# A recommendation tower: SyncE left with the row loads alone, ScalarE given the other transfers, and the drains of the last block shared

## The chip, the core and the metric

The kernel runs on one core of a Trainium2 chip. Each time is device microseconds from launch to end; the kernel before took 384.65 us (median of three runs, 384.38 to 385.39).

## The reference

The inputs are a dense array of 2048 samples x 128, 26 row numbers per sample, 26 tables of rows of 128 floats, and three weight matrices. In numpy terms:

```python
e = stack([tbl_f[ids[:, f]] for f in range(26)], axis=1)        # 2048 x 26 x 128
c = concatenate([e, dense[:, None, :]], axis=1)                 # 27 features of 128
z = einsum('bfd,bgd->bfg', c, c)[:, triu_i, triu_j]             # 351 dot products a sample
h = relu(concatenate([z, dense], 1) @ W_top1 + b_top1)          # 479 -> 512
h = relu(h @ W_top2 + b_top2)                                   # 512 -> 256
y = h @ W_top3                                                  # 256 -> 1
```

## The kernel before

The 2048 samples are 16 tiles of 128, taken in 8 superblocks `s` of two tiles `t`. A feature reaches the array `features` (feature dimension on the partitions) in one of three ways.

Eight small tables (`ONEHOT`) are looked up by matmuls: VectorE builds one-hot columns (`build`, L950) from row numbers that stand on every partition (`ids_all`), and TensorE multiplies them with the table's high and low halves (`lookup_part`, L471). For superblocks 1 to 7 the numbers are spread from a DRAM copy, `ids_dram`, over 125 partitions, in two halves of four tables (`spread_ids`, L350 to L356): one DMA where the two tiles lie in order in the ring of three feature slots, two DMAs of 256-byte pieces where they do not.

The other 18 tables are gathered by GpSimd, one indirect DMA for each table and tile (`gather`, L424), into `rows[:, t, ...]`. A gather for (s, t) may start once the rows of (s-1, t) are drained. For five of the sixteen tiles (`BY_ROW_TILES`) table 9 is left out of this and loaded by SyncE: `load_rows` reads 16 row addresses into SyncE's registers with one load (L375), and issues 16 DMAs of 512 bytes, one for each sample (L380). There are two buffers of such rows, so tile n waits until tile n-2 is drained.

The dense rows come by a DMA of their own, two for each superblock. `rows_fill` (L516) transposes groups of up to four features through three PSUM banks, and ScalarE drains each bank into `features` (`drain_rows`; all copies of ScalarE bear L766). The groups are [12..15], [17..20], [21..24], [25, dense], [0, 3, 6, 9], [4]; the last two need the last gathers of a tile.

Then eight steps of `gram` (L545) compute the dot products, ScalarE drains each (four copies of 27 partitions), with the next superblock's lookups between the steps; VectorE transposes and packs them (`pack`), and TensorE runs the two layers (`layer1`, `layer2`) of the block before. All engines have their order written out by hand, and wait on semaphores.

SyncE's order before is: the eight tables and two dense tiles; the store of `ids_dram`; half a spread for superblock 1; 28 pieces of W_top1 and its bias (L362, L363); the other half; the dense part `w1d` (L365); and then for every tile from (1, 0) on: wait until tile (s-1, t) is drained, dense rows, three batches of 16 rows, and half a spread of superblock s+1. W_top2 and the head's weights (L393 to L395) follow tile (1, 1)'s dense rows, after a wait for `w1z_lo_ready`, which VectorE sends in superblock 0 after ScalarE's `high_w1z`.

The last block has no lookups left to run beside its gram steps. In its second tile ScalarE drains gram steps 0, 2, 4, 6 and VectorE 1, 3, 5, 7, through four banks; `tile_layer2` (L626, L630) of the first tile uses one of these banks and so waits for all drains; `pack_last` packs in three pieces, and `last_z_fill`, `last_layer1` and `tile_layer2` follow. `tile_layer3` adds the bias (L1049) and takes the product with W_top3 (L1051).

Of the kernel before, what the change touches and what calls it, by code (L numbers as in the profile page):

```python
# [22 lines left out]
def dlrm_tower(nc, dense, ids, tables, w1, b1, w2, b2, w3, out):  # L23
    fp32, f32r = mybir.dt.float32, mybir.dt.float32r
    fp16, i32, u8 = mybir.dt.float16, mybir.dt.int32, mybir.dt.uint8
    ALU = mybir.AluOpType
# [35 lines left out]
    ROW_BATCH, ROW_BYTES = 16, 4 * D  # L62
    BY_ROW, BY_ROW_TILES = 9, [(2, 1), (3, 1), (5, 0), (6, 0), (7, 0)]
    BATCHES = [3] * 13 + [1]
# [55 lines left out]
    QG = QUADS // GP  # L120
    GW, GC = 3 * FP + F, F - 1
# [15 lines left out]
    with ctx:  # L137
# [79 lines left out]
        tile_h2p = [fillp[0][:, 0:N2], fillp[1][:, 0:N2]]  # L217
# [77 lines left out]

        def last_tile(s, t):
            return s * 2 + t == TILES - 1
# [25 lines left out]
        @block.sync  # L323
        def _(sp):
            ids_v = ids.rearrange("(p t) f -> p t f", t=TILES)

            sp.dma_start(gather_ids[:, :, :], ids_v).then_inc(gather_ids_loaded, 16)

            def load_dense(t, tile):
                sp.dma_start(rows[:, t, DENSE_SLOT, :], dense_v[:, tile, :]).then_inc(dense_loaded[t], 16)  # L330

            for k, f in enumerate(ONEHOT):
                rows_v = tables[f].rearrange("(p k) d -> p k d", k=CH)
                if k == ROWS_PLACES:
                    sp.wait_ge(pads_zeroed[2], 1)
                elif k == NO - 1:
                    sp.wait_ge(grams_zeroed, 1)
                    sp.wait_ge(ones_made, 2)
                sp.dma_start(table_raw[k][0:RS], rows_v[0:RS]).then_inc(table_loaded[k], 16)
                sp.dma_start(table_raw[k][RS:RP], rows_v[RS:RP]).then_inc(table_loaded[k], 16)  # L340
                if k < 2:
                    load_dense(k, k)

            sp.wait_ge(ids_ready, 1)
            sp.dma_start(ids_dram, ids_rows[0:SUPER * NT, :]).then_inc(ids_stored, 16)
            sp.wait_ge(ids_stored, 16)

            def spread_ids(u, half):

                sp.wait_ge(onehot_built, ((u - 1) * NO + (half + 1) * HALF) * 2)  # L350
                row = ids_dram[u * NT + half * HALF:u * NT + (half + 1) * HALF, :]
                if first_tile(u % RING) == 0:
                    sp.dma_start(ids_half_of(half), bass.AP(row.tensor, row.offset, [[0, RP], [SB, HALF], [1, SB]])).then_inc(ids_spread[half], 16)
                else:
                    for t in range(2):
                        sp.dma_start(ids_half_of(half)[:, :, (1 - t) * P:(2 - t) * P],  # L356
                                     bass.AP(row.tensor, row.offset + t * P, [[0, RP], [SB, HALF], [1, P]])).then_inc(ids_spread[half], 16)

            spread_ids(1, 0)
            sp.wait_ge(w1z_zeroed, 2)  # L360
            for c, at, row, n in W1Z_RUNS:
                sp.dma_start(w1z_raw[c][at:at + n, :], w1[row:row + n, :]).then_inc(w1z_loaded, 16)  # L362
            sp.dma_start(w1z_raw[0][ZK:ZK + 1, :], b1.unsqueeze(0)).then_inc(w1z_loaded, 16)  # L363
            spread_ids(1, 1)
# [18 lines left out]
            batches = iter(range(len(BY_ROW_TILES) * (P // ROW_BATCH)))  # L383
            by_row_bytes = tables[BY_ROW].rearrange("v d -> (v d)").bitcast(u8)
            sp.wait_ge(row_ids_ready, 1)
            for s in range(1, SUPER):
                for t in range(2):

                    wait_drained(sp, s - 1, ROWT[t][-1])
                    load_dense(t, s * 2 + t)  # L390
                    if s == 1 and t == 1:
                        sp.wait_ge(w1z_lo_ready, ZC)
                        sp.dma_start(w2_raw, w2.rearrange("(c p) n -> p c n", p=P)).then_inc(w2_loaded, 16)  # L393
                        sp.dma_start(w3_rows, bass.AP(w3.tensor, w3.offset, [[0, P], [1, N2]])).then_inc(head_loaded, 16)
                        sp.dma_start(b2_rows, bass.AP(b2.tensor, b2.offset, [[0, P], [1, N2]])).then_inc(head_loaded, 16)  # L395
                    for batch in itertools.islice(batches, BATCHES[2 * (s - 1) + t]):
                        load_rows(batch)
                    if s < SUPER - 1:
                        spread_ids(s + 1, t)
            assert next(batches, None) is None  # L400
# [39 lines left out]
        def _(pe):  # L440
# [178 lines left out]
            def tile_layer2(t, half):  # L619
                if t == 0 and half == 0:  # L620
                    pe.wait_ge(gram_drained_dve, GP // 2)
                    pe.wait_ge(gram_drained, (TILES - 1) * GP + GP // 2)
                pe.wait_ge(tile_h1_ready, t * 2 + half + 1)
                for c in (2 * half, 2 * half + 1):
                    for w in (w2_hi, w2_lo):
                        pe.matmul(tile_h2p[t], h1[:, c, t * P:(t + 1) * P], w[:, c, :],  # L626
                                  start=(c == 0 and w is w2_hi), stop=False)
# [4 lines left out]
                if half == 1:  # L632
                    last.then_inc(tile_h2_filled, 1)

# [12 lines left out]
            def superblock(s, phase):  # L647
# [21 lines left out]
                if not ahead:  # L669
# [21 lines left out]
                    rows_fill(s, 1, 4)  # L691
                    rows_fill(s, 1, 5)
                    first_tile_layer1(2)
# [3 lines left out]
                    tile_layer2(0, 0)  # L697
                    last_z_fill(0)
                    tile_layer2(0, 1)
# [14 lines left out]
                rows_fill(s, 1, 2)  # L714
                if mlp:
                    layer2(s - 1, 0, 1)
                rows_fill(s, 1, 3)
                if mlp:
                    layer2(s - 1, 1, 0)
                rows_fill(s, 1, 4)  # L720
# [43 lines left out]
        def _(act):  # L764
# [23 lines left out]
            def drain_gram(s, t, g):  # L788
# [4 lines left out]
                for j in range(4):  # L793
# [60 lines left out]

            def superblock(s, phase):
# [11 lines left out]
                drain_grams(s, 0, range(GP))  # L867
                if ahead:
                    drain_lookup(s + 1, after, 0)
                    drain_lookup(s + 1, after, 1)  # L870
                for g in range(4):
                    drain_rows(s, phase, 1, g)
# [6 lines left out]
                if ahead:  # L879
                    high_z(s, 0)  # L880
                    drain_grams(s, 1, range(0, 6))
# [3 lines left out]
                else:  # L885
                    drain_grams(s, 1, range(0, GP, 2))
                    tile_relu1(0, 1)
                    for c in range(ZC):
# [15 lines left out]
            for k in range(NO):  # L904
# [5 lines left out]
                if k in (3, 5):  # L910

                    drain_lookup(0, 0, k // 2 - 1)
            drain_lookup(0, 0, NL - 2)
            for g in range(len(GROUPS)):
# [12 lines left out]
        def _(dve):  # L927
# [54 lines left out]
            def pack_last():  # L982
                dve.wait_ge(gram_drained, (TILES - 1) * GP + GP // 2)
                dve.wait_ge(gram_drained_dve, GP // 2)
# [53 lines left out]
            def drain_gram(g):  # L1038
                dve.wait_ge(gram_filled, (TILES - 1) * GP + g + 1)
                for j in range(4):  # L1040
# [5 lines left out]
            def tile_layer3(t):  # L1046
                dve.wait_ge(y_ready, SUPER - 1 + t)
                dve.wait_ge(tile_h2_filled, t + 1)  # L1048
                dve.tensor_tensor(tile_h2p[t], tile_h2p[t], b2_rows, ALU.add).then_inc(tile_h2_ready, 1)  # L1049
                dve.wait_ge(tile_h2_ready, t + 1)  # L1050
# [3 lines left out]
            def superblock(s):  # L1054
# [3 lines left out]
                if not ahead:  # L1058
# [6 lines left out]
                    for g in range(1, GP, 2):  # L1065
                        drain_gram(g)
                    tile_low_h1(0, 1)
# [94 lines left out]
```

## Time and profile before

| | us |
|---|---|
| median of the runs | 384.65 |
| profiled execution, its own time | 385.44 |
| its span | 383.3 |
| TensorE busy | 362.7 (95%) |
| GpSimd busy | 273.1 (71%) |
| VectorE busy | 253.6 (66%) |
| ScalarE busy | 237.1 (62%) |

The span is the time from the first to the last instruction of one execution; the profiled execution's own time is 2.1 us more. A busy share counts the recorded work of an engine and leaves out its issue of DMAs. So SyncE has no share at all, and GpSimd's share leaves out the gap after each gather. The mean granted clock of TensorE is 0.987 of full speed.

### The profile page before, as it was taken

The numbers are of one execution on the slowest core, as the hardware profiler recorded it, in microseconds if no ns is written. First come the engines' busy times: TensorE is split into PE (matmuls) and PEld (weight loads), VectorE is DVE, ScalarE is ACT, GpSimd is POOL, SyncE is SP. The second block draws the span as 40 slices with busy tenths as digits, with TensorE's granted clock in tenths as the row PEclk, the third lists the DMA queues.
The fourth block names the chain that finished last, engine by engine and source line by source line (L and its number), as shares of the span: only waits on it lengthen the run. The fifth ranks groups of instructions, "written<-read, shape, count | busy, mean of one in ns | idle before, by whom it ended". The sixth has DMA issues, their size and how long they took to land. (4 is left out here: it accounts for less than half of the span.)

```text
span 383.3 us, 10086 instructions
## 1 busy us (share of the span) xinstructions
PE 362.7 (95%) x3018; PEld 350.9 (92%) x3018; DVE 253.6 (66%) x1263; ACT 237.1 (62%) x697; POOL 273.1 (71%) x290
## 2 busy tenths in 40 slices
PE   5899989999998999999999999999999999999886
PEld 4878979999997999989999999989998999989786
DVE  7799867667776567657685667666684567751345
ACT  4455578766765566655667566656757557666551
POOL 5777777777777777777777777777777777777600
PEclk9599999999999999999999999999999999999999
DMA  7974522513231322313232322213141322211100
GB/s 201 237 167 130 126 57 60 162 56 83 59 91 51 83 60 64 83 51 93 58 84 59 81 60 67 77 56 90 52 91 52 90 58 59 56 50 56 49 3 1
DMA packets 22913, 30.29 MB, mean 79 GB/s; under 512 B 12195, under 2 KB 15851, under 8 KB 22859
## 3 DMA queue, kind: packets, MB, share of 16 engines
q0 software_dynamic: 9056, 18.56, 18.7%
q1 hardware_dynamic: 13803, 11.09, 10.8%
q8 instruction: 24, 0.39, 0.5%
q14 instruction: 30, 0.25, 0.2%
HBM read 29.59 MB, written 0.05 MB: 77 GB/s over the span
## 5 line engine op out<-in xcount | busy, mean ns | idle before, releaser
L424 POOL DMA_INDIRECT rows<-in_tbl,gather_ids x283 | 272.3, 962 | 88.4 <-issue 86.0
L950 DVE TENSOR_SCALAR onehot<-ids_all 125x128 fp32r<-125x128 f16 (+1 forms) x960 | 160.7, 253 | 43.2 <-PE lookp L471 39.7
L766 ACT ACTIVATE gram_sb<-gramp 27x104 f32<-27x104 f32 x488 | 121.6, 249 | 71.8 <-PE gramp L545 66.9
L545 PE MATMUL gramp<-features 128*123 128x104 f32 x992 | 122.7, 269 | 4.1 <-ACT features L766 4.1
L545 PEld LDWEIGHTS gramp<-features 128*123 128x123 f32 x992 | 116.1, 187 | 5.8 <-issue 5.8
L471 PE MATMUL lookp<-onehot,table_hi 125*128 125x256 f32 x512 | 91.8, 302 | 0.2
L471 PE MATMUL lookp<-onehot,table_lo 125*128 125x256 f32 x512 | 82.9, 285 | 0.0
L471 PEld LDWEIGHTS lookp<-onehot,table_hi 125*128 125x128 f32 x512 | 70.7, 193 | 2.1 <-DVE onehot L950 1.5
L471 PEld LDWEIGHTS lookp<-onehot,table_lo 125*128 125x128 f32 x512 | 71.4, 192 | 0.2
L957 DVE STREAM_TRANSPOSE gram_sb<-gram_sb 128x832 f32<-128x832 f32 (+2 forms) x18 | 17.1, 947 | 41.9 <-issue 30.0
L766 ACT ACTIVATE features<-fillp 128x512 f32<-128x512 f32 (+1 forms) x64 | 34.8, 549 | 7.6 <-PE fillp L516 7.6
L766 ACT ACTIVATE features<-gramp 128x512 f32<-128x512 f32 (+2 forms) x36 | 30.8, 855 | 10.6 <-PE gramp L516 5.6
L766 ACT ACTIVATE features<-lookp 128x512 f32<-128x512 f32 x32 | 26.1, 862 | 16.3 <-PE lookp L471 16.0
L516 PE MATMUL fillp<-ident,rows 128*128 128x128 f32 x176 | 29.9, 275 | 5.0 <-DMA rows<-in_tbl,gather_ids 4.8
L516 PEld LDWEIGHTS fillp<-ident,rows 128*128 128x128 f32 x176 | 21.1, 140 | 8.1 <-issue 5.3
L568 PE MATMUL mlpp<-zT_hi,w1z_hi 126*128 126x256 f32 (+1 forms) x84 | 24.9, 296 | 0.0
L830 ACT ACTIVATE h<-mlpp 128x512 fp32r<-128x512 f32 x14 | 8.4, 598 | 25.5 <-PE mlpp L568 25.5
L568 PE MATMUL mlpp<-zT_lo,w1z_hi 126*128 126x256 f32 (+1 forms) x84 | 23.5, 280 | 0.0
L568 PE MATMUL mlpp<-zT_hi,w1z_lo 126*128 126x256 f32 (+1 forms) x84 | 23.4, 279 | 0.0
L516 PE MATMUL gramp<-ident,rows 128*128 128x128 f32 x123 | 18.8, 274 | 0.8 <-DMA rows<-in_tbl,gather_ids 0.6
L582 PE MATMUL mlpp<-w_hi,h 128*128 128x256 f32 x56 | 18.0, 322 | 0.0
L965 DVE COPY scratch<-gram_sb 128x78 f32<-128x78 f32 (+2 forms) x144 | 16.6, 188 | 0.6
(106 smaller groups left out, 316.6 us busy)
## 6 DMA issues: line engine op xcount, KB each, us to landing
rows_by_row<-in_tbl SPq DMA_DIRECT2D x640, 0.5 KB
rows<-in_tbl,gather_ids POOLq DMA_INDIRECT x283, 2.5
ids_all<-ids_dram SPq DMA_DIRECT2D x8, 250.0 KB
features<-in_tbl SPq DMA_DIRECT2D x4, 448.0 KB
ids_all<-ids_dram SPq DMA_DIRECT2D x12, 125.0 KB
rows<-in_r_dense_x SPq DMA_DIRECT2D x16, 64.0 KB
rows<-in_tbl SPq DMA_DIRECT2D x2, 448.0 KB
stage<-in_W_top SPq DMA_DIRECT2D x1, 512.0 KB, 5.4
```

Source lines behind the costliest of these rows:

```text
L424: pool.indirect_dma_start(rows[:, t, SLOTS.index(f), :], None, tables[f], bass.IndirectOffsetOnAxis(ap=gather_ids[:, s * 2 + t, f:f + 1], ...
L471: last = pe.matmul(lookp[g % 2][:, j * SB:(j + 1) * SB], table[:, k, half * CH // 2 + c, :], onehot[:, m % HOTS, c, :], start=(n == 0 and ...
L516: last = pe.transpose(fillp[bank][:, j * D:(j + 1) * D], src, ident[:, :])
L545: last = pe.matmul(bank[0:GW, q * 4 * GC:(q + 1) * 4 * GC], quad.rearrange("d j f -> d (j f)")[:, 0:GW], quad[:, :, 0:GC], start=True, sto ...
L568: last = pe.matmul(units(n), w[z_rows(c), c, n * P:(n + 1) * P], zT[z_rows(c), c, :], start=False, stop=(c == ZC - 1 and w is w1z_lo), ski ...
L582: last = pe.matmul(mlpp[:, 0, t * N2:(t + 1) * N2], h[:, c, t * P:(t + 1) * P], w[:, c, :], start=(c == 0 and w is w2_hi and h is h1), sto ...
L766: return act.activation(o, i, ACT.Copy)
L830: act.activation(h1[:, 2 * half:2 * half + 2, :], mlpp[:, half, :].rearrange("p (n k) -> p n k", n=2), ACT.Relu).then_inc(h1_ready, 1)
L950: last = dve.tensor_scalar(onehot[:, m % HOTS, c, at], ids_all[0:RP, g, j, at], float(half * CH // 2 + c), None, ALU.is_equal)
L957: return dve.transpose(gramsT[:, :, :].rearrange("p g f -> p (g f)")[:, flat], grams[:, :, :].rearrange("p g q -> p (g q)")[:, flat])
L965: last = dve.tensor_copy(z[:, t, ZAT[b]:ZAT[b] + ZB * n].rearrange("p (r n) -> p r n", r=ZB), rows_b)
```

## The change

`BY_ROW_TILES` becomes (1, 1), (2, 1), ..., (7, 1): seven tiles, with 32 rows to a batch. SyncE keeps the tables, the first two dense tiles, the store of `ids_dram`, `w1d`, the second weights (ahead of the fifth batch) and the rows; it waits for nothing else but the drain of row tile n-2.

ScalarE issues the rest. The first half spread and the 28 + 1 pieces of W_top1 stand between its copies of the tables and its first drains. In each superblock the dense rows of the next one go out after gram drain 1 of each tile, and the half spreads after gram drain 3.

In superblocks 0 to 6 two row groups move ahead of parts of layer 2. In the last block gram steps 6 and 7 are each drained half by ScalarE and half by VectorE; `tile_layer2` of the first tile goes to a bank that is free and no longer waits for drains; part 2 of its first layer moves ahead of the last row group; the head's bias for the last tile is put into PSUM by a matmul.

```diff
-    ROW_BATCH, ROW_BYTES = 16, 4 * D
-    BY_ROW, BY_ROW_TILES = 9, [(2, 1), (3, 1), (5, 0), (6, 0), (7, 0)]
-    BATCHES = [3] * 13 + [1]
+    ROW_BATCH, ROW_BYTES = 32, 4 * D
+    BY_ROW, BY_ROW_TILES = 9, [(s, 1) for s in range(1, SUPER)]
+    SECOND_WEIGHTS = P // ROW_BATCH
...
+    SHARED = (GP - 2, GP - 1)
+    LAST_DRAINS = (GP - len(SHARED)) // 2 + len(SHARED)
...
-        tile_h2p = [fillp[0][:, 0:N2], fillp[1][:, 0:N2]]
+        tile_h2p = [lookp[0][:, 2 * P:2 * P + N2], fillp[1][:, 0:N2]]
...
             sp.wait_ge(row_ids_ready, 1)
-            for s in range(1, SUPER):
-                for t in range(2):
-
-                    wait_drained(sp, s - 1, ROWT[t][-1])
-                    load_dense(t, s * 2 + t)
...
-                    for batch in itertools.islice(batches, BATCHES[2 * (s - 1) + t]):
-                        load_rows(batch)
-                    if s < SUPER - 1:
-                        spread_ids(s + 1, t)
+            for batch in range(len(BY_ROW_TILES) * (P // ROW_BATCH)):
+                if batch == SECOND_WEIGHTS:
+                    sp.wait_ge(w1z_lo_ready, ZC)
+                    sp.dma_start(w2_raw, w2.rearrange("(c p) n -> p c n", p=P)).then_inc(w2_loaded, 16)
+                    sp.dma_start(w3_rows, bass.AP(w3.tensor, w3.offset, [[0, P], [1, N2]])).then_inc(head_loaded, 16)
+                    sp.dma_start(b2_rows, bass.AP(b2.tensor, b2.offset, [[0, P], [1, N2]])).then_inc(head_loaded, 16)
+                load_rows(batch)
...
+            def last_bias():
+
+                pe.wait_ge(gram_drained_dve, LAST_DRAINS)
+                pe.wait_ge(gram_drained, (TILES - 1) * GP + LAST_DRAINS)
+                pe.wait_ge(head_loaded, 2 * 16)
+                pe.matmul(tile_h2p[1], ident[:, :], b2_rows, start=True, stop=False)
...
                     rows_fill(s, 1, 4)
+                    first_tile_layer1(2)
                     rows_fill(s, 1, 5)
-                    first_tile_layer1(2)
...
                     tile_layer2(0, 0)
+                    tile_layer2(0, 1)
                     last_z_fill(0)
-                    tile_layer2(0, 1)
+                    last_bias()
...
+                rows_fill(s, 1, 3)
                 if mlp:
                     layer2(s - 1, 0, 1)
-                rows_fill(s, 1, 3)
+                rows_fill(s, 1, 4)
                 if mlp:
                     layer2(s - 1, 1, 0)
-                rows_fill(s, 1, 4)
...
+            def next_dense(s, t):
+
+                wait_drained(act, s, ROWT[t][DENSE_GROUP])
+                load_dense(act, t, (s + 1) * 2 + t)
...
+                    drain_grams(s, 0, range(0, 2))
+                    next_dense(s, 0)
+                    drain_grams(s, 0, range(2, 4))
+                    next_ids(s + 1, 1)
+                    drain_grams(s, 0, range(4, GP))
...
+            next_ids(1, 0)
+            act.wait_ge(w1z_zeroed, 2)
+            for c, at, row, n in W1Z_RUNS[:len(W1Z_RUNS) // 2]:
+                act.dma_start(w1z_raw[c][at:at + n, :], w1[row:row + n, :]).then_inc(w1z_loaded, 16)
             drain_lookup(0, 0, NL - 2)
+            for c, at, row, n in W1Z_RUNS[len(W1Z_RUNS) // 2:]:
+                act.dma_start(w1z_raw[c][at:at + n, :], w1[row:row + n, :]).then_inc(w1z_loaded, 16)
+            act.dma_start(w1z_raw[0][ZK:ZK + 1, :], b1.unsqueeze(0)).then_inc(w1z_loaded, 16)
             for g in range(len(GROUPS)):
                 drain_rows(0, 0, 0, g)
...
                     tile_low_h1(0, 0)
-                    for g in range(1, GP, 2):
+                    tile_low_h1(0, 1)
+                    for g in range(1, SHARED[0], 2):
                         drain_gram(g)
-                    tile_low_h1(0, 1)
+                    for g in SHARED:
+                        drain_gram(g, (2, 3))
                     pack_last()
```

## Rows read from the trace of the kernel before

**Rows 1.** Busy time of each engine over the whole span, from the page.
```profile
PE 362.7 (95%) x3018; PEld 350.9 (92%) x3018; DVE 253.6 (66%) x1263; ACT 237.1 (62%) x697; POOL 273.1 (71%) x290
```
**Rows 2.** The gathers' line: durations (min/median/max), idle time before them, who waited for them.
```profile
L424 POOL DMA_INDIRECT rows<-in_tbl,gather_ids x283: 940/945/1692, 4.0 to 361.4; - x142
  issue: 86.0, 282
  PE fillp L516: 4.8, 9
```
**Rows 3.** TensorE's waits from 115 to 358 us: total, times, longest.
```profile
PE fillp L516 <- DMA rows<-in_tbl,gather_ids: 4.3, 8, 0.7
PE gramp L545 <- ACT features L766: 1.9, 5, 0.4
PE gramp L516 <- DMA rows<-in_tbl,gather_ids: 0.6, 1, 0.6
```
**Rows 4.** SyncE's timeline: start, time over which this many DMAs were issued.
```profile
25.83 1.01 SPq L356 DMA_DIRECT2D ids_all<-ids_dram  x2
26.88 5.58 SPq L362 DMA_DIRECT2D stage<-in_W_top  x13
32.51 5.19 SPq L362 DMA_DIRECT2D head<-in_W_top  x15
...
66.94 0.40 SPq L393 DMA_DIRECT2D stage<-in_W_top  x1
...
67.93 1.98 SPq L395 DMA_DIRECT2D head<-in_b_top  x1
...
91.95 18.52 SPq L380 DMA_DIRECT2D rows_by_row<-in_tbl  x48
...
152.12 1.63 SPq L330 DMA_DIRECT2D rows<-in_r_dense_x  x1
...
325.68 5.09 SPq L380 DMA_DIRECT2D rows_by_row<-in_tbl  x16
```
**Rows 5.** SyncE's loads of 16 addresses into registers: min/median/max ns.
```profile
L375 SPq TENSOR_LOAD <-row_ids x40: 1147/1238/1377, 45.0 to 324.4; - x40
```
**Rows 6.** ScalarE's timeline at the start, with the idle time before a step.
```profile
25.95 1.06 ACT L766 ACTIVATE table_hi<-gram_sb 125x1024 fp32r<-125x1024 f32 x1
30.90 1.07 ACT L766 ACTIVATE features<-lookp 128x512 f32<-128x512 f32 x1 [3.89 <-PE lookp L471]
31.77 0.63 ACT L766 ACTIVATE features<-fillp 128x512 f32<-128x512 f32 x1
...
34.81 0.40 ACT L766 ACTIVATE features<-fillp 128x256 f32<-128x256 f32 x1 [1.19 <-PE fillp L516]
...
37.31 0.61 ACT L766 ACTIVATE features<-lookp 128x512 f32<-128x512 f32 x1 [0.71 <-PE lookp L471]
```
**Rows 7.** Stretches of the start: busy us of each engine, granted clock, DMA share, GB/s.
```profile
4.50:7.80 3.30, 1.10 (x8) 0.65 (x8) 2.41 (x11) 2.10 (x4) 2.59 (x3) 1.00 0.96 242
7.90:18.10 10.20, 8.55 (x32) 7.31 (x33) 8.01 (x20) 5.28 (x7) 7.72 (x8) 0.50 1.04 233
```
**Rows 8.** TensorE's timeline in the last block's second tile.
```profile
362.87 0.60 PE L516 MATMUL gramp<-ident,rows 128*128 128x128 f32 x4
363.97 0.30 PE L516 MATMUL fillp<-ident,rows 128*128 128x128 f32 x1 [0.50 <-DMA rows<-in_tbl,gather_ids]
364.11 1.50 PE L598 MATMUL lookp<-features 127*128 127x128 f32 x12
...
373.65 0.39 PE L626 MATMUL fillp<-w_hi,h 128*128 128x256 f32 x1 [1.18 <-DVE gram_sb L1043]
```
**Rows 9.** VectorE's timeline after the last gram step.
```profile
372.51 1.09 DVE L1043 COPY gram_sb<-gramp 27x104 f32<-27x104 f32 x4 [0.63 <-PE gramp L545]
...
373.97 0.37 DVE L957 STREAM_TRANSPOSE gram_sb<-gram_sb 128x192 f32<-128x192 f32 x1
...
380.48 0.43 DVE L1049 TENSOR_TENSOR fillp<-fillp,head 128x256 f32<-128x256 f32 x1 [0.68 <-PE fillp L630]
```

More of the change, by code:

```diff
@@ L294, in spreads_until, with spread_ids, load_dense @@
             return sum(1 + first_tile(u % RING) for u in range(1, s + 1))
+        def spread_ids(eng, u, half):
+            eng.wait_ge(onehot_built, ((u - 1) * NO + (half + 1) * HALF) * 2)
+            row = ids_dram[u * NT + half * HALF:u * NT + (half + 1) * HALF, :]
+            if first_tile(u % RING) == 0:
+                eng.dma_start(ids_half_of(half), bass.AP(row.tensor, row.offset, [[0, RP], [SB, HALF], [1, SB]])).then_inc(ids_spread[half], 16)
+            else:
+                for t in range(2):
+                    eng.dma_start(ids_half_of(half)[:, :, (1 - t) * P:(2 - t) * P],
+                                  bass.AP(row.tensor, row.offset + t * P, [[0, RP], [SB, HALF], [1, P]])).then_inc(ids_spread[half], 16)
+        def load_dense(eng, t, tile):
+            eng.dma_start(rows[:, t, DENSE_SLOT, :], dense_v[:, tile, :]).then_inc(dense_loaded[t], 16)
         def last_tile(s, t):
@@ L327, in _ @@
             sp.dma_start(gather_ids[:, :, :], ids_v).then_inc(gather_ids_loaded, 16)
-            def load_dense(t, tile):
-                sp.dma_start(rows[:, t, DENSE_SLOT, :], dense_v[:, tile, :]).then_inc(dense_loaded[t], 16)
             for k, f in enumerate(ONEHOT):
@@ L341, in _ @@
                 if k < 2:
-                    load_dense(k, k)
+                    load_dense(sp, k, k)
             sp.wait_ge(ids_ready, 1)
             sp.dma_start(ids_dram, ids_rows[0:SUPER * NT, :]).then_inc(ids_stored, 16)
[L346 to L354, printed above, removed]
-                    for t in range(2):
[L356 to L364, printed above, removed]
             sp.dma_start(w1d[:, :], w1[PAIRS:PAIRS + D, :]).then_inc(weights_loaded, 16)
@@ L381, in load_rows @@
                                  by_row_bytes[bass.ds(place, ROW_BYTES)].unsqueeze(0)).then_inc(rows_by_row_loaded[n % 2], 16)
-            batches = iter(range(len(BY_ROW_TILES) * (P // ROW_BATCH)))
             by_row_bytes = tables[BY_ROW].rearrange("v d -> (v d)").bitcast(u8)
             sp.wait_ge(row_ids_ready, 1)
-            for s in range(1, SUPER):
-                for t in range(2):
-                    wait_drained(sp, s - 1, ROWT[t][-1])
-                    load_dense(t, s * 2 + t)
[L391 to L395, printed above, removed]
-                    for batch in itertools.islice(batches, BATCHES[2 * (s - 1) + t]):
-                        load_rows(batch)
-                    if s < SUPER - 1:
-                        spread_ids(s + 1, t)
-            assert next(batches, None) is None
+            for batch in range(len(BY_ROW_TILES) * (P // ROW_BATCH)):
[5 more added lines that the diff above has]
+                load_rows(batch)
             sp.wait_ge(y_ready, SUPER + 1)
@@ L620, in tile_layer2 @@
                 if t == 0 and half == 0:
-                    pe.wait_ge(gram_drained_dve, GP // 2)
-                    pe.wait_ge(gram_drained, (TILES - 1) * GP + GP // 2)
+                    pe.wait_ge(tile_h1_lo_ready, 2)
                 pe.wait_ge(tile_h1_ready, t * 2 + half + 1)
@@ L626, in tile_layer2 @@
                         pe.matmul(tile_h2p[t], h1[:, c, t * P:(t + 1) * P], w[:, c, :],
-                                  start=(c == 0 and w is w2_hi), stop=False)
+                                  start=(t == 0 and c == 0 and w is w2_hi), stop=False)
                 pe.wait_ge(tile_h1_lo_ready, t * 2 + half + 1)
@@ L786, in drain_rows, with drain_gram @@
                 last.then_inc(bank_drained[bank], 1)
-            def drain_gram(s, t, g):
+            def drain_gram(s, t, g, js=range(4)):
                 act.wait_ge(gram_filled, s * (2 * GP) + GP * t + g + 1)
@@ L792, in drain_gram @@
                     act.wait_ge(grams_zeroed, 1)
-                for j in range(4):
+                for j in js:
                     at = slice(FP * j, FP * j + F)
@@ L853, in drain_grams, with next_ids @@
                         high_w2(g)
+            def next_dense(s, t):
+                wait_drained(act, s, ROWT[t][DENSE_GROUP])
+                load_dense(act, t, (s + 1) * 2 + t)
+            def next_ids(u, half):
+                if u == 1 and half == 0:
+                    act.wait_ge(ids_stored, 16)
+                spread_ids(act, u, half)
             def superblock(s, phase):
@@ L866, in superblock @@
                     relu1(s - 1, 1)
-                drain_grams(s, 0, range(GP))
                 if ahead:
+                    drain_grams(s, 0, range(0, 2))
[3 more added lines that the diff above has]
+                    drain_grams(s, 0, range(4, GP))
                     drain_lookup(s + 1, after, 0)
                     drain_lookup(s + 1, after, 1)
+                else:
+                    drain_grams(s, 0, range(GP))
                 for g in range(4):
@@ L880, in superblock @@
                     high_z(s, 0)
-                    drain_grams(s, 1, range(0, 6))
+                    drain_grams(s, 1, range(0, 2))
+                    next_dense(s, 1)
+                    drain_grams(s, 1, range(2, 4))
+                    if s + 2 < SUPER:
+                        next_ids(s + 2, 0)
+                    drain_grams(s, 1, range(4, 6))
                     drain_lookup(s + 1, after, 2)
@@ L885, in superblock @@
                 else:
-                    drain_grams(s, 1, range(0, GP, 2))
                     tile_relu1(0, 1)
+                    drain_grams(s, 1, range(0, SHARED[0], 2))
+                    for g in SHARED:
+                        drain_gram(s, 1, g, (0, 1))
                     for c in range(ZC):
@@ L982, in pack_last @@
             def pack_last():
-                dve.wait_ge(gram_drained, (TILES - 1) * GP + GP // 2)
-                dve.wait_ge(gram_drained_dve, GP // 2)
+                dve.wait_ge(gram_drained, (TILES - 1) * GP + LAST_DRAINS)
+                dve.wait_ge(gram_drained_dve, LAST_DRAINS)
                 dve.wait_ge(z_packed, TILES - 1)
@@ L1036, in join_w1z, with drain_gram @@
                 last.then_inc(w1z_joined, 1)
-            def drain_gram(g):
+            def drain_gram(g, js=range(4)):
                 dve.wait_ge(gram_filled, (TILES - 1) * GP + g + 1)
-                for j in range(4):
+                for j in js:
                     at = slice(FP * j, FP * j + F)
@@ L1048, in tile_layer3 @@
                 dve.wait_ge(tile_h2_filled, t + 1)
-                dve.tensor_tensor(tile_h2p[t], tile_h2p[t], b2_rows, ALU.add).then_inc(tile_h2_ready, 1)
-                dve.wait_ge(tile_h2_ready, t + 1)
+                if t == 0:
+                    dve.tensor_tensor(tile_h2p[t], tile_h2p[t], b2_rows, ALU.add).then_inc(tile_h2_ready, 1)
+                    dve.wait_ge(tile_h2_ready, 1)
                 dve.scalar_tensor_tensor(tile_h2p[t], tile_h2p[t], 0.0, w3_rows, ALU.max, ALU.mult,
@@ L1064, in superblock @@
                     tile_low_h1(0, 0)
-                    for g in range(1, GP, 2):
+                    tile_low_h1(0, 1)
+                    for g in range(1, SHARED[0], 2):
                         drain_gram(g)
-                    tile_low_h1(0, 1)
+                    for g in SHARED:
+                        drain_gram(g, (2, 3))
                     pack_last()
```

## The prediction, made before the changed kernel ran

> **What bounds the kernel now.** I read the busy shares first: TensorE 95%, no other engine above 71% [rows 1]. That would make it a TensorE kernel, so a cut elsewhere should bring nothing. The line of the gathers says otherwise. A gather takes 0.945 us and 0.30 us pass before the next (86.0 us over 282), so 283 of them make one row without a hole from 4.0 to 362.4 us [rows 2]. GpSimd is full too; its 71% only leaves the gaps out. The two engines run as a tied pair: TensorE waits 4.8 us in nine places for gathered rows [rows 2], and nearly all of this is after 115 us [rows 3]. Up to 115 us TensorE sets the pace, from there GpSimd does, by about half a microsecond a block. The end hangs on GpSimd: the last gather ends at 362.35, its rows are transposed at 363.97, and 19.3 us of dependent work follow up to 383.3 [rows 2, 8].
>
> So TensorE has, from 115 us on, this much time that it can give back if it comes late: 4.3 + 0.6 for rows and 1.9 for ScalarE's drains before the second tile's gram (the moved row groups let these end sooner) [rows 3], and 0.5 before the last transposes [rows 8]. Together 7.3 us. A delay of TensorE at the start is absorbed up to there and shown beyond it.
>
> **GpSimd.** Seven tiles by row in place of five take two gathers out: 2 x 1.25 = 2.5 us less before the last rows [rows 2]. One of them is gone before the third block, the other in the last one.
>
> **ScalarE's start: the cost.** Before, SyncE issued the half spread in 1.01 us, 13 pieces of W_top1 in 5.58 and 15 in 5.19 [rows 4]. The first 13 include one that waited long behind the spread's small pieces. No row shows a DMA issued by ScalarE. Bounds: nothing (the issue runs beside its copies), or the price on SyncE. I take SyncE's price, the nearest row. Then: the last table copy ends at 27.0 [rows 6], the spread to 28.0, 14 pieces to 33.9, the lookup drain (30.90 before) to 34.8, 14 pieces and the bias to about 40. The idle 3.89 us before that drain hides half of the first group, and nothing hides the second. The row drains, at 31.77 before [rows 6], start 8 us late. Behind them is TensorE: it has filled its three banks and can fill no fourth until the first is drained, so it stands from about 34.3 to 40. ScalarE's own waits in this stretch (1.19 us before the fourth group, 0.71 before the last lookup drain [rows 6]) shrink, which leaves 6.1 us at the first gram.
>
> The clock comes on top. Early in this trace TensorE worked 1.10 of 3.3 us, and then the granted clock stood at half (1.2 in place of 2.4 GHz) for 10.2 us though it was busy for 8.55 of them [rows 7]. A hole of over 5 us should do the same. At half clock the last lookups and perhaps the first gram steps double; between nothing and 4 us, I take 1.5. TensorE's delay is D = 7.6 us (6 to 10).
>
> **ScalarE in the blocks: nothing.** A plain transfer takes 0.40 us to issue, a spread in two pieces 1.0 [rows 4]. They stand between gram drains, where ScalarE now stands idle before each drain; two banks give each drain over 1 us of room. If that room were gone, 7 blocks x 2.8 us would be at stake; I price it at 0 to 1 us. The spreads go out later than before, but still four gram steps and a packing ahead of the one-hot columns that need them.
>
> **SyncE's row loads: the narrow place.** 48 rows with two address loads inside take 18.52 us, 16 rows alone 5.09 [rows 4]. A boundary is then (18.52 - 3 x 5.09) / 2 = 1.62 us, of which the load is 1.24 [rows 5]. A tile of 128 rows in batches of 32 takes 8 x 5.09 + 4 x 1.62 = 47.2 us, if a load of 32 addresses takes no longer than one of 16. The first tile is done by about 60 us. The other six must wait for the second weights, and these for `w1z_lo_ready`: before, the first of them went out at 66.94 [rows 4]. That signal follows TensorE, so it comes at 66.9 + 7.6 = 74.5. Three issues make it 75.9 to 77.5 (0.4, about 0.5, and 0.5 to 1.98 [rows 4]). Six tiles add 283: 359 to 361. The last gather needed 1.6 us from its end to its transposes [rows 2, 8], so the rows are there at 361 to 362.5. The transposes that need them stood at 362.87 [rows 8], and would come at 363.2 now. It fits with 1 to 2 us to spare. The price of a load of 32 is not in the trace: between that of 16 (1.24) and twice it (2.48), a choice that is multiplied by 24 loads. The rows nearest to it are 40 loads between 1.15 and 1.38 [rows 5]; I take 1.24.
>
> The Trainium skill, "DMA: Bandwidth & Descriptors", section "Latency and other measured facts", gives such a load a floor of about 600 ns. By that page the remaining 0.64 us belong to 16 values, and 32 would take an estimated 1.9 us, 24 x 0.64 = 15 us over the seven tiles; no row here has another count to check it by, and it speaks against this change.
>
> **The last block.** Steps 6 and 7 are drained in halves. VectorE's last drain took 1.09 us from 372.51 (four copies), then a subtraction stood before the first turn at 373.97 [rows 9]. Now two copies, 0.55, and the turn follows: it starts at 373.1, 0.9 us sooner. TensorE's wait of 1.18 us [rows 8] is filled with the first tile's layer 2, which no longer waits, so its second half is off the path between the packed pieces. Pieces two and three follow the turns, and the last piece, whose transposition stood behind layer 2, gains about 1.0. The added bias matmul lies before the second piece is packed. The bias addition of 0.43 us and its step to the next (380.48 to 380.95, 0.47) go [rows 9]. Sum 1.5 us (1.0 to 1.8). Part 2 of layer 1 ahead of the last group is half of the twelve records that take 1.50 us from 364.11 [rows 8]; it gains 0.7 only if the last gather is still what is waited for.
>
> **Sum.** GpSimd alone would give -2.5 - 0.7 - 1.5 = -4.7. TensorE comes D - 7.3 = +0.3 late at the last transposes, against -2.5 for GpSimd, so it is TensorE that decides: +0.3 - 1.5 = -1.2 us. From the profiled 385.44 this is 384.2; that execution lies 0.8 above the median of the runs, so I name 383.4 us, and 381.5 to 386 as this case's own range.
>
> **Rivals.**
> *A, the start is cheap* (ScalarE issues beside its copies, D under 2 us). For it: a DMA is not the copy datapath's work. Against: on SyncE nothing is issued faster than 0.33 us. Then GpSimd decides, -4.7: 380.0 us, and up to 381.5.
> *B, the row loads are late.* The place is the wait in the fifth group's transposes of tile (7, 1), the price 24 times what a load of 32 costs over one of 16, and it decides from about 0.05 us on, since only 1 to 2 us are spare. At 1.4 us a load it is +2 to 3 (386), at 2.48 us +28 less the 2 us of the last block (410); halfway, about 397. For it: twice the values. Against: all 40 loads lie close together and look like one round trip. The same place fails if split spreads on ScalarE's queue hold up SyncE's: behind one, a dense transfer took 1.63 in place of 0.40 us [rows 4], and four such pairs lie after the first tile, 5 us. The Trainium skill, same page, section "Issuing engines are not separate DMA queues", says that DMAs of all issuers run on the same 16 engines; by that rule moving the spreads would free SyncE's issue time only.
> *C, the hole costs more:* half clock until the gram steps are under way, D of 10 to 12, +1.2 to 3.2: 386 to 388.
>
> **Chances.** Forecast 0.42, A 0.22, B 0.31, C 0.05. A measurement of this kernel can tell 0.3%, 1.15 us, from no change. The forecast's case gives 0.22 faster, 0.17 same, 0.03 slower; A is faster; B 0.03 same and 0.28 slower; C slower. Together 0.44, 0.20, 0.36. The range reaches from A's 380 to B's middle, 398, which leaves out most of B's far half.
>
> **What would show it.** ScalarE's row drains of the first tile at 38 to 40 us, with TensorE idle before and half clock behind (if not: A). TensorE without waits for gathered rows in the middle, and GpSimd's last gather at 359.8. The address loads at 1.2 us; their duration times 24 says at once whether B holds, and so does a wait for `rows_by_row` before L516. `last_z_fill` within 1.5 us of the last gram step, and one VectorE instruction at the end. The forecast is wrong if TensorE waits for SyncE's rows at all.

## The result

The changed kernel took 412.26 us (median of four runs, 410.17 to 413.57) against 384.54 for the kernel before. The ratio is 1.071, 95% interval 1.067 to 1.075: by the ratio 27 us slower, where 383.4 was forecast and 398 was the upper end of the range.

Busy shares and granted clock of the changed kernel, from its page:

```profile
PE 366.9 (90%) x3020; PEld 355.3 (87%) x3020; DVE 252.5 (62%) x1262; ACT 237.4 (58%) x697; POOL 271.1 (66%) x288
...
PEclk9998699999999999999999999998899988999889
```

TensorE does the same work [rows 1] and stands longer. The clock line (40 equal slices of the span, granted clock in tenths) has four dips. The waits of the changed kernel (total, times, longest) name what TensorE stood for:

```profile
PE gramp L501 <- DMA rows_by_row<-in_tbl: 21.0, 3, 7.5
...
PE fillp L501 <- ACT features L758: 9.8, 2, 9.4
```

There are three waits for SyncE's rows, none of which was there before, and one long wait (9.4 us) at the start for ScalarE. The waits for gathered rows of [rows 2] are gone from the list. SyncE's own timeline, to be laid beside [rows 4], and its address loads, beside [rows 5]:

```profile
12.32 49.52 SPq L374 DMA_DIRECT2D rows_by_row<-in_tbl  x128
78.11 0.42 SPq L382 DMA_DIRECT2D stage<-in_W_top  x1
...
79.12 1.66 SPq L384 DMA_DIRECT2D head<-in_b_top  x1
83.08 304.55 SPq L374 DMA_DIRECT2D rows_by_row<-in_tbl  x768
```
```profile
L369 SPq TENSOR_LOAD <-row_ids x28: 2107/2164/2239, 10.1 to 375.2; - x28
```
```profile
SPq L382 <- DVE w1z_lo L1048: 16.3, 1, 16.3
```

A load of 32 addresses takes 2.16 us, one of 16 took 1.24. Between the first row tile and the second SyncE stands for 16.3 us, up to 78.1: beside the drain of row tile n-2 it does wait for `w1z_lo_ready`, ahead of the second weights. From there on it has no such pause: six tiles take 304.6 us from 83.1 on, 50.8 a tile, and the last row is issued at 387.6. TensorE, as long as it does not wait for them, comes to the row tiles every 42.7 us (their transposes start at 109.0, 151.7, 194.5 and 237.2). So SyncE loses 8 us a superblock, its lead is used up between (4, 1) and (5, 1), and from there each superblock waits. The start is in ScalarE's timeline, beside [rows 6]:

```profile
25.19 0.47 ACTq L306 DMA_DIRECT2D ids_all<-ids_dram  x1
25.70 6.01 ACTq L932 DMA_DIRECT2D stage<-in_W_top  x1
...
31.73 5.77 ACTq L932 DMA_DIRECT2D stage<-in_W_top  x12
...
37.90 1.03 ACT L758 ACTIVATE features<-lookp 128x512 f32<-128x512 f32 x1 [10.80 <-issue]
37.92 5.09 ACTq L935 DMA_DIRECT2D head<-in_W_top  x14
...
43.36 0.60 ACT L758 ACTIVATE features<-fillp 128x512 f32<-128x512 f32 x1 [4.42 <-issue]
```

The first piece of W_top1 alone holds ScalarE for 6.0 us; the lookup drain comes at 37.90 for 30.90 and the first row drain at 43.36 for 31.77. Four stretches of the changed kernel, two holes (stretches in which TensorE stands) and what follows each (busy us of TensorE, its weight loads, VectorE, ScalarE and GpSimd, then granted clock, DMA share, GB/s; beside [rows 7]):

```profile
34.60:44.00 9.40, 0.04 (x1) 0.00 (x0) 3.67 (x16) 1.67 (x3) 7.26 (x8) 0.63 0.35 95
44.00:48.00 4.00, 3.99 (x21) 3.65 (x22) 0.37 (x3) 2.87 (x6) 3.05 (x4) 0.60 0.24 70
280.00:286.20 6.20, 0.10 (x2) 0.05 (x2) 1.26 (x8) 0.00 (x0) 4.68 (x6) 0.72 0.19 54
286.20:290.00 3.80, 3.80 (x20) 3.80 (x21) 0.00 (x0) 1.56 (x3) 2.89 (x4) 0.56 0.19 52
```

In each hole the clock falls to half. A mean of 0.56 over 3.8 us of work behind the hole at 280 is a mixture of full and half clock: (1 - 0.56) x 2 x 3.8 = 3.3 us at 1.2 GHz, of which half, an estimated 1.7 us, is lost. TensorE then takes 44.5 us to the next row tile in place of 42.7. This does not add up from hole to hole, as SyncE sets the pace there: TensorE comes later and waits less. Only what is lost behind the last hole reaches the end.

### The profile page after: what moved, and what is told of

Its sections match the earlier page's. It is cut to its first block and busy times, and to the rows that moved or that the text cites. A ratio compares the mean times of both kernels' runs of the same rounds, so it can differ in the third digit from the quotient of the medians.

```text
span 408.4 us, 10587 instructions
## 1 busy us (share of the span) xinstructions
PE 366.9 (90%) x3020; PEld 355.3 (87%) x3020; DVE 252.5 (62%) x1262; ACT 237.4 (58%) x697; POOL 271.1 (66%) x288
## 5 line engine op out<-in xcount | busy, mean ns | idle before, releaser
L501 PE MATMUL gramp<-ident,rows_by_row 128*128 128x128 f32 x7 | 2.5, 359 | 21.0 <-DMA rows_by_row<-in_tbl 21.0
L501 PEld LDWEIGHTS gramp<-ident,rows_by_row 128*128 128x128 f32 x7 | 1.1, 157 | 21.7 <-DMA rows_by_row<-in_tbl 21.7
L1017 DVE TENSOR_TENSOR zT_lo<-mlpp,zT_hi 126x384 fp32r<-126x384 f32 x7 | 3.9, 558 | 25.4 <-ACT zT_hi L758 25.4
```

What stands on the lines that cost most here:

```text
L501: last = pe.transpose(fillp[bank][:, j * D:(j + 1) * D], src, ident[:, :])
L1017: dve.tensor_tensor(zT_lo[0:ZK, :, t * P:(t + 1) * P], zp[t].rearrange("k (c n) -> k c n", c=ZC), zT_hi[0:ZK, :, t * P:(t + 1) * P], ALU.s ...
```

## The experiments

Ratios are to the kernel before, run beside each. The theory after the comparison: SyncE cannot issue seven tiles in time because the address load grows with its values; the hole at the start comes on top, and is mostly absorbed (TensorE makes it up where it would else have waited for GpSimd) if the rows are in time. The rival: the start made SyncE and TensorE late, and the rows follow from it.

**e1: five row tiles, one batch size for each.**

```diff
-    BY_ROW, BY_ROW_TILES = 9, [(s, 1) for s in range(1, SUPER)]
+    SIZES = [32, 16, 8, 32, 4]
+    BY_ROW, BY_ROW_TILES = 9, [(2, 1), (3, 1), (5, 0), (6, 0), (7, 0)]
...
```

> The changed kernel with the five row tiles of before ((2,1), (3,1), (5,0), (6,0), (7,0)) in batches of 32, 16, 8, 32 and 4, one size for each tile; all else as changed, ScalarE's issues at the start too. Theory 1, the late rows cost most of it and the start delay is mostly absorbed: TensorE does not wait for SyncE's rows, its first gram still comes at about 49 us, the delay has shrunk to about 2 to 4 us at the last transposes, and the time is 385 to 388 us. Rival 1, the start delay or ScalarE's issues in the blocks are not absorbed: the 11 us at the first gram reach the end, 394 us or more. On the address load: if it grows by the value (1.24 us for 16 and 2.16 for 32 give 58 ns a value and 0.3 fixed), 8 values take 0.78 us and 4 take 0.55; if it has a floor and steps, 4 and 8 values take the same, 1 us or more.

384.91 us, ratio 1.0036 (1.0014 to 1.0057). TensorE waits for no row of SyncE's. The hole at the start is still there in full (8.6 us), and most of its lateness is gone at the end (TensorE's timeline of e1, and of e3 for comparison, which has the same tiles and no such hole):

```profile
42.97 0.69 PE L502 MATMUL fillp<-ident,rows 128*128 128x128 f32 x2 [8.57 <-ACT features L759]
...
49.13 1.08 PE L531 MATMUL gramp<-features 128*123 128x104 f32 x8 [0.79 <-ACT features L759]
...
365.13 0.27 PE L502 MATMUL fillp<-ident,rows 128*128 128x128 f32 x1
```
```profile
362.76 0.28 PE L505 MATMUL fillp<-ident,rows 128*128 128x128 f32 x1
```

e3's first gram comes at 38.24, so 10.9 us of delay at the first gram have become 2.4 at the last transposes: 8.5 us were absorbed. With the start as it is and the rows in time, 0.4% of the 7.1% are left; so it is the late rows that cost the changed kernel nearly all of its 27 us. The loads of e1 by the size of the batch, stretch by stretch (8 loads of 16, twelve of the 8-value ones, 33 of which 32 are of 4 values):

```profile
L369 SPq TENSOR_LOAD <-row_ids x8: 1172/1230/1242, 80.2 to 126.3; - x8
...
L369 SPq TENSOR_LOAD <-row_ids x12: 710/804/964, 153.0 to 192.3; - x12
...
L369 SPq TENSOR_LOAD <-row_ids x33: 462/565/2229, 248.3 to 322.5; - x33
```

4, 8, 16, 32 values take 0.57, 0.80, 1.23, 2.16 to 2.22 us: about 0.33 us, and 0.054 to 0.062 us a value.

**e5: the same DMAs, half the addresses loaded.** Batches of 32 rows use 16 addresses twice each; every DMA and every wait stays. The kernel leaves out half of table 9's addresses in the seven tiles, so half of these rows are the wrong ones.

```diff
-                    row_ids[k:k + 1, t, c:c + ROW_BATCH], ...
+                    row_ids[k:k + 1, t, c:c + ROW_BATCH // 2], ...
...
-                for j, place in enumerate(places):
+                for j, place in enumerate(tuple(places) * 2):
```

> The changed kernel as it is, seven tiles and ScalarE's issues at the start, but each batch of 32 row DMAs reads 16 addresses and uses each of them twice (half of table 9's rows in the seven tiles are the wrong ones). The number of DMAs, their queue and every wait stay. Theory 1, the length of the address load is what made the rows late: 24 loads x 0.92 us = 22 us come off SyncE's last six tiles, the last rows go out at about 365 in place of 387.6, and the time is 385 to 388 us. Rival, the rows are late through the 0.32 us of each row DMA and the late second weights alone: it stays above 400.

388.53 us, ratio 1.0091 (1.0064 to 1.0119): of the 7.1%, 6.2 are gone (24 us), with 24 x 0.91 = 22 us of loads. SyncE's loads and timeline, and what is left of TensorE's wait:

```profile
L369 SPq TENSOR_LOAD <-row_ids x28: 1203/1252/1310, 10.0 to 353.9; - x28
```
```profile
82.09 283.54 SPq L374 DMA_DIRECT2D rows_by_row<-in_tbl  x768
```
```profile
366.65 0.33 PE L501 MATMUL gramp<-ident,rows_by_row 128*128 128x128 f32 x1 [1.70 <-DMA rows_by_row<-in_tbl]
...
368.55 1.08 PE L530 MATMUL gramp<-features 128*123 128x104 f32 x8
```

This is the price that the prediction put on a load, in the changed kernel. Six tiles take 283.5 us from the first row DMA to the last, and 284.9 with the load in front (80.75 to 365.63), where its sum had 283. Even so the last rows are 1.7 us late. The late start moves both the rows and TensorE, so it is not shown that the start alone makes them late. An estimate from e5's figures: with the second weights 3.9 us sooner, at the 74.5 of the forecast, the row would be transposed at about 362.7, and e3, which has no hole at the start, begins these transposes at 361.65.

**e2: the pieces of W_top1 on SyncE, ahead of the rows; seven tiles.**

```diff
             sp.dma_start(w1d[:, :], w1[PAIRS:PAIRS + D, :]).then_inc(weights_loaded, 16)
+            sp.wait_ge(w1z_zeroed, 2)
+            for c, at, row, n in W1Z_RUNS:
+                sp.dma_start(w1z_raw[c][at:at + n, :], w1[row:row + n, :]).then_inc(w1z_loaded, 16)
...
```

> The changed kernel with seven row tiles, and only the 28 + 1 pieces of W_top1 given back to SyncE, ahead of its row loads. Theory 1: the hole of 9.4 us at the start goes (first gram at 38 to 39 us), but SyncE's rate of 50.8 us a tile stays; six tiles from about 73 us end at 378, so the last rows are still some 16 us late and the time is 398 to 402 us. Rival 1, it was the start that made the rows late: without it the time falls to 383 us or below.

412.66 us, ratio 1.0748 (1.0720 to 1.0777), 11 us above the upper end of what was expected. The edit took the hole of 9.4 us away (the first gram is at 37.4) and gave SyncE a late start instead.

```profile
10.27 13.60 SPq L362 DMA_DIRECT2D stage<-in_W_top  x13
23.91 5.62 SPq L362 DMA_DIRECT2D head<-in_W_top  x15
...
32.17 49.05 SPq L378 DMA_DIRECT2D rows_by_row<-in_tbl  x128
```

Right behind the tables, 13 pieces take 13.6 us to issue where they took 5.58 before. The first tile is done at 81.2 in place of 61.8, and the last six begin at 85.0 in place of the expected 73. The sum of the expectation fails in this one term. TensorE also waits 3.5 us in the next lookups, for one-hot columns whose row numbers came late by ScalarE's spread.

**e7: the pieces on SyncE after the second batch; seven tiles.**

```diff
+                if batch == 2:
+                    sp.wait_ge(w1z_zeroed, 2)
+                    for c, at, row, n in W1Z_RUNS:
+                        sp.dma_start(w1z_raw[c][at:at + n, :], w1[row:row + n, :]).then_inc(w1z_loaded, 16)
...
```

> The changed kernel with seven tiles, and the pieces of W_top1 issued by SyncE after the second batch of rows, when the tables have landed (in e2 they queued behind the tables for 20 us). Theory 1: no hole at the start, pieces in about 10 us, SyncE then never waits: 10 + 7 x 50.8 + 10 + 3 = 379, rows at 380, time 400 to 403 us. So the start costs 10 of the 27 us and SyncE's own rate for seven tiles the rest. Rival, the start alone was at fault: 383 or below.

403.77 us, ratio 1.0474 (1.0440 to 1.0508). SyncE's timeline and TensorE's wait:

```profile
35.48 4.21 SPq L388 DMA_DIRECT2D stage<-in_W_top  x13
...
75.42 305.18 SPq L374 DMA_DIRECT2D rows_by_row<-in_tbl  x768
```
```profile
PE gramp L506 <- DMA rows_by_row<-in_tbl: 18.1, 3, 6.9
```

The first gram is at 38.0, SyncE no longer stands ahead of the second weights, and the kernel is still 18 us slower than before. So a start without a hole brings 2.4% back (9 us), of which 7.7 are SyncE's last six tiles starting sooner (75.42 for 83.08). The rival theory falls: seven tiles of 50.8 us do not fit. Nor would they without the 16.3 us that SyncE stands in the changed kernel: by estimate the last row would then be issued at 387.6 - 16.3 = 371.3, still 8 us behind the 362.87 of [rows 8].

**e8: batches of 16 in the changed kernel** (`ROW_BATCH` 16 for 32).

> The changed kernel with batches of 16 rows in place of 32 and nothing else: 48 address loads in place of 24 after the second weights, each 1.25 us in place of 2.16 if the load grows by the value. 48 x 1.25 - 24 x 2.16 = 8 us more on SyncE's last six tiles, and with 24 more boundaries of 0.1 us the last rows go out at about 398: 420 to 424 us. If batches made no difference (load time strictly by the value) it would be 412 as with 32.

420.50 us, ratio 1.0971 (1.0923 to 1.1019).

```profile
L369 SPq TENSOR_LOAD <-row_ids x56: 1210/1257/1533, 10.1 to 389.9; - x56
```
```profile
80.32 316.38 SPq L374 DMA_DIRECT2D rows_by_row<-in_tbl  x768
```

Six tiles take 316.4 us, 12 more than with 32. So a batch of 32 does save something over two of 16: 12 us over 24 loads fewer is 0.5 us each, the fixed part and the gaps around a load, 2 us a tile. The part that grows with the values stays.

**e6: the spread behind the pieces on ScalarE; five tiles.**

```diff
...
-            next_ids(1, 0)
             act.wait_ge(w1z_zeroed, 2)
...
             act.dma_start(w1z_raw[0][ZK:ZK + 1, :], b1.unsqueeze(0)).then_inc(w1z_loaded, 16)
+            next_ids(1, 0)
```

> The changed kernel with five row tiles (batches of 32), and on ScalarE the half spread for superblock 1 behind the pieces of W_top1 in place of ahead of them. Theory 1, the 6.0 us of the first piece are its wait behind the spread's 1000 small pieces in ScalarE's queue: now each piece takes 0.25 to 0.45 us, the first group is hidden in ScalarE's idle time before the lookup drain, and the row drains start at 36 to 38 us in place of 43.4. Rival, ScalarE's queue is slow at 26 us because the tables' and rows' traffic of SyncE fills the DMA engines: the first pieces still take several microseconds.

388.90 us, one run, so the time itself decides nothing here. ScalarE's timeline:

```profile
30.91 0.32 ACTq L931 DMA_DIRECT2D head<-in_W_top  x1
31.27 1.08 ACT L758 ACTIVATE features<-lookp 128x512 f32<-128x512 f32 x1 [4.68 <-PE lookp L456]
...
36.74 6.83 ACTq L306 DMA_DIRECT2D ids_all<-ids_dram  x2
43.62 0.60 ACT L758 ACTIVATE features<-fillp 128x512 f32<-128x512 f32 x1 [11.27 <-issue]
```

Half of the theory holds: no piece takes 6 us now (the longest 2.6), the first group is hidden and the lookup drain is in time at 31.27. But the two DMAs of the spread take 6.8 us behind the pieces (one of them 6.5), and the row drains come at 43.62 as in the changed kernel. So the 6 us belong neither to the piece nor to the spread; in both orders a DMA of the later group waits. In f1, with no pieces in ScalarE's queue, the same spread takes 0.53 and 0.45 us. What such a DMA waits for was not measured and stays open.

**e3 and e4: parts that help.** e3 joins e1's tiles (batches of 32) with e2's pieces on SyncE; e4 is the kernel before with the rearranged compute alone (row groups, shared drains, bias matmul).

> Both together: five row tiles as before in batches of 32, and the pieces of W_top1 on SyncE. Theory 1: neither hole is left, GpSimd sets the end as before; the moved part of layer 1 gives 0.7 us and the last block 1.0, so 382.5 to 383.5 us. Rival: ScalarE's issues inside the blocks (dense rows, spreads) cost TensorE 1 to 3 us, 384.5 to 387.

> The kernel before with only the rearranged compute of the change: row groups ahead of layer 2 parts, shared drains of steps 6 and 7, the first tile's layer 2 in a free bank, the bias by a matmul. SyncE and the row tiles are as before. Theory 1: 0.7 us from the part of layer 1 and about 1.0 from the last block, 382.5 to 383.4 us. Rival: it gives nothing that can be measured, 384.3 or more, since the path through the packed pieces is what bounds the end.

e3: 382.51 us, ratio 0.9957 (0.9942 to 0.9971). e4: 382.74 us, ratio 0.9965 (0.9954 to 0.9977). The two agree, and both are as expected, so ScalarE's dense rows and spreads inside the blocks cost nothing that reaches the end. A cost of TensorE that is absorbed on the way would not show in this: e3 has one, 2.8 us of waiting for one-hot columns in the lookups behind the first gram steps. e4's last block, VectorE's timeline (to [rows 9]) and TensorE's (to [rows 8]):

```profile
371.63 0.55 DVE L1054 COPY gram_sb<-gramp 27x104 f32<-27x104 f32 x2
372.27 0.38 DVE L968 STREAM_TRANSPOSE gram_sb<-gram_sb 128x192 f32<-128x192 f32 x1
```
```profile
363.45 0.27 PE L518 MATMUL fillp<-ident,rows 128*128 128x128 f32 x1
363.56 0.83 PE L600 MATMUL lookp<-features 127*128 127x128 f32 x6
364.50 1.08 PE L547 MATMUL gramp<-features 128*123 128x104 f32 x8
```

Two copies of 0.55 us and the turn right behind them. From the first gram step to the end e4 takes 381.1 - 364.50 = 16.6 us; the kernel before took 17.9 (its gram began at 365.44), so 1.3 us come from the last block. The moved part of layer 1 leaves six records behind the last transposes where there were twelve, and the gram starts 1.05 us after them in place of 1.47: 0.4.

**f1 and f2: six tiles and five.** f1 is e7's order with six tiles, (5, 1) left to GpSimd; f2 has the five of before.

```diff
-    BY_ROW, BY_ROW_TILES = 9, [(s, 1) for s in range(1, SUPER)]
+    BY_ROW, BY_ROW_TILES = 9, [(1, 1), (2, 1), (3, 1), (4, 1), (6, 1), (7, 1)]
```

> The same with six row tiles, (5, 1) left to GpSimd: SyncE is done by about 330 us, 30 us early. No hole is left anywhere, GpSimd's line is one gather (1.25 us) shorter than in e3, and the time is 381 to 382 us, below both kernels. Rival: TensorE is at its own limit and the gather brings nothing, 382.5 as e3.

> f1_six_mid with the five row tiles of before, so that the two differ by one gather of GpSimd alone. If GpSimd's line decides, this is 1.2 us longer than the kernel with six tiles, 0.3% in the ratio; if TensorE decides, the same ratio within 0.1%.

> The kernel with six tiles once more, beside the one with five, for their difference: ratio 0.9955 as before, against 0.9985 for five tiles if GpSimd's line decides and 0.996 if TensorE does.

f1: 383.62 us, ratio 0.9955 (0.9939 to 0.9972), and again 382.57 us, 0.9950 (0.9931 to 0.9968). f2: 383.19 us, 0.9966 (0.9947 to 0.9985). Waits of TensorE in the second trace of f1, the end of GpSimd's line in it and TensorE's last transposes:

```profile
PE fillp L506 <- DMA rows<-in_tbl,gather_ids: 3.9, 6, 1.0
PE gramp L506 <- DMA rows<-in_tbl,gather_ids: 2.0, 2, 1.7
```
```profile
358.30 0.94 POOL L414 DMA_INDIRECT rows<-in_tbl,gather_ids  x1 [0.30 <-issue]
```
```profile
362.57 0.27 PE L506 MATMUL fillp<-ident,rows 128*128 128x128 f32 x1
```

SyncE is done 30 us ahead, and the kernel is 0.5% faster than before, hardly more than e3 and e4 are; the 381 to 382 us that were expected did not come, and by the ratio f1 stands where its rival had it, with e3. TensorE waits for gathered rows again in the middle of the kernel, but not at the end: the last gather ends at 359.24 and its rows are transposed at 362.57 without a wait, 3.3 us later where it was 1.6 before [rows 2, 8]. So at the end GpSimd is no longer what is waited for. The sixth tile's share, 0.16% between f2 and f1, points the way of GpSimd's line, but the intervals overlap; it is not shown.

## Why the prediction was wrong, by its own steps

**The tied pair, and what is absorbed: right in mechanism, near in size.** The prediction let TensorE give back 7.3 us; e1 gave back 8.5. Its "half a microsecond a block" was too small: before, TensorE came to row tiles 44.2 us apart (144.5 and 188.7), and in the changed kernel, where it was late and did not wait, 42.7.

**SyncE's row loads: the step that failed.** The sum "six tiles add 283" was right but for one term and 2 us: e5, with a load of 1.25 us, took 284.9 with its first load. The term was the load of 32 addresses, put at that of one of 16 because 40 loads lay close together. They lay close together because all had 16 values; rows of one size bear on their spread and not on the next size. It measured 2.16 us, and 24 x 0.92 = 22 of the 27 us are this term (e5 against the changed kernel, in ratio: 1.071 to 1.009). What e5 still has above the forecast (1.009 for 0.997) comes from the next step and its 1.7 us of waiting for rows. The place, the multiplier and the ends of the price were named as rival B, which gave 410 us for 2.48 us a load. The error was then made twice: in the choice of the lower end, and in a range that ended at that rival's middle.

The Trainium skill, "DMA: Bandwidth & Descriptors", section "Latency and other measured facts", gives such a load a floor of about 600 ns. With it the prediction estimated 1.9 us for 32 values. Four values took 0.57 us in e1's trace (0.46 at the shortest), somewhat under that floor, and the measurement decides; 2.16 for 32 lies above the estimate, since 4 to 16 values already show 0.055 us each in place of 0.04. The estimate pointed the right way, and rival B was given 0.31.

**ScalarE's start: right in mechanism, mis-sized.** The row drains were put at about 40 us and came at 43.4; the delay D at the first gram was put at 7.6 and measured 49.26 - 38.06 = 11.2. The one piece that waits behind the spread lasted 4.3 us longer than the sum had it: 1.69 us on SyncE before, 6.01 on ScalarE. Rival A falls: DMAs do start while a copy of ScalarE runs (the spread at 24.64 beside a copy from 24.57), but the drains behind the pieces waited 10.80 and 4.42 us until these were issued. (That "nothing is issued faster than 0.33 us" on SyncE was misread: pieces took from 0.25 us there.) D lies where rival C had it, 10 to 12, but by that piece and not by the clock. D also moved SyncE: the second weights went out at 78.11 in place of the 74.5 that was forecast, and the last six tiles' rows at 83.08.

**The clock: right.** It fell in the hole of 9.4 us, and in each of the three later ones. The prediction priced it once; of the later ones only the last reaches the end, with about 1 us.

**GpSimd's gain:** never reached the end, as TensorE no longer waited for it.

**The last block: 1.5 forecast, 1.3 measured;** the moved part of layer 1 0.4 for 0.7. Both are differences of single traces. In the changed kernel itself, TensorE's and VectorE's timelines show the same path:

```profile
388.77 0.47 PE L501 MATMUL gramp<-ident,rows_by_row 128*128 128x128 f32 x1 [7.49 <-DMA rows_by_row<-in_tbl]
...
391.81 1.07 PE L530 MATMUL gramp<-features 128*123 128x104 f32 x8
```
```profile
399.58 0.38 DVE L980 STREAM_TRANSPOSE gram_sb<-gram_sb 128x192 f32<-128x192 f32 x1
...
406.02 0.43 DVE L1075 SCALAR_TENSOR_TENSOR fillp<-fillp,head 128x256 f32<-128x256 f32 x1 [0.67 <-PE fillp L614]
```

From the gram at 391.81 to the end at 408.4 are 16.6 us, as in e4. The stretch between the row wait and this gram took 3.0 us (388.77 to 391.81), 1.1 more than the 1.9 of the same steps in e5 (366.65 to 368.55): the granted clock was 0.51 in it, and 1.00 in e5.

**ScalarE's issues inside the blocks: nothing that reaches the end, as forecast** (e3 and e4 alike).

## What to carry to other kernels

Where a queue must keep up with a pace, write its rate and the pace as two numbers for each block: here 50.8 us a tile against 42.7 to 44. The difference was invisible in the first four row tiles, as long as SyncE's lead lasted, and then set the end. If a cost that no row shows is multiplied by 24, the forecast is a forecast of that cost; its bounds belong whole into the range, and one row at another size says more than forty at the same. A DMA moved to another engine can wait there too, and longer (6.01 us for 1.69 here), and everything behind it on that engine waits along; put a group of many small DMAs where nothing stands behind it.

## What the runs showed of the hardware

- A load of values into SyncE's registers takes 0.57, 0.80, 1.23 and about 2.2 us for 4, 8, 16 and 32 values.
- A row DMA with an address from a register takes SyncE 0.32 to 0.33 us from one to the next (16 rows in 5.09 us before, a batch of 32 in the changed kernel from 83.1 to 93.5).
- The issue of a DMA can last far longer than the 0.3 us of most: 6.0 us behind the spread on ScalarE, 13.6 us for 13 pieces behind the tables on SyncE. It need not be the issuer's own DMAs that it stands behind. In e3, where SyncE issued the pieces and ScalarE had only the spread, ScalarE's timeline reads:

```profile
24.72 0.54 ACTq L306 DMA_DIRECT2D ids_all<-ids_dram  x1
...
25.29 3.65 ACTq L306 DMA_DIRECT2D ids_all<-ids_dram  x1
```

  That is 3.65 us for 0.45 in f1, whose SyncE issues small rows at that time. What the issue waits for no run shows. The Trainium skill, "DMA: Bandwidth & Descriptors", section "Issuing engines are not separate DMA queues", says that the DMAs of all issuing engines run on the same 16 DMA engines; the trace of e3 is in line with that, but does not show that this is what the issue waited for.
- Holes of 6.1 to 9.4 us on TensorE were followed by half clock; behind the hole at 280 us it cost an estimated 1.7 us of work.
